# A four-layer Mamba scan with cross-attention: the next block's first steps prepared in one order with the MLP

## The diff under test

- The loop now runs three times and the last block is written out behind it. Steps -2 and -1 of a block are no longer at the start of its own iteration: for the first block they stand ahead of the loop, for the others they are dealt into the attention and MLP part of the block before. `NEXT_AT` says after which MLP job which slots of them come, on TensorE, ScalarE and VectorE alike.
- The MLP's jobs have one order, `MLP_ORDER`, in which the first "down" comes after 12 "up" and not after 16. They take five PSUM banks in turn, banks 0 to 4, and not eight; banks 5 to 7 are left to the preparation.
- The four row loads of `hT` have a semaphore each, and a row's load is issued once its four output tiles are read. The first layer's weights are loaded during the attention. W2 is loaded later than W1, with a semaphore of its own; some tiles lie elsewhere in the arena, so that none of this collides.
- In the prefix the tables and banks are new: `out0`, `out1` and `xp` are issued in parts, each `xi` and `z` in a slot of its own, and the norm earlier by a slot or two.

The tile views, the names of the semaphores and the tables `PRE_ACT` and `PRE_BANK` are left out here, as is the old `PRE_DVE`.

```diff
-PRE_PE = {0: [("dxT1", 0)], 2: [("dxT2", 0)], 3: [("yt3", -1)], 4: [("dxT3", 0), ("out0", -1)], 5: [("out1", -1)],
-          8: [("ms", 1)], 12: [("xi0", 1), ("xi1", 1)], 13: [("xi2", 1)], 15: [("xi3", 1)], 16: [("yt0", 0)],
-          18: [("z0", 1), ("z1", 1)], 20: [("z2", 1), ("z3", 1)], 21: [("xp", 1)], 22: [("yt1", 0)],
-          24: [("bT", 1), ("dt0", 1)], 26: [("dt1", 1)], 27: [("yt2", 0)], 28: [("dt2", 1)], 29: [("dxT0", 1)],
-          30: [("dt3", 1)]}
+PRE_PE = {0: [("out0.0", -1), ("out0.1", -1)], 1: [("out0.2", -1)], 2: [("out1.0", -1), ("out1.1", -1)],
+          3: [("yt3", -1), ("out1.2", -1)], 4: [("out0.3", -1), ("out1.3", -1)], 5: [("dxT1", 0)], 7: [("ms", 1)],
+          9: [("dxT2", 0)], 10: [("xi0", 1)], 11: [("xi1", 1)], 13: [("dxT3", 0), ("xi2", 1)], 14: [("xi3", 1)],
+          15: [("z0", 1)], 16: [("z1", 1)], 17: [("yt0", 0), ("z2", 1)], 18: [("z3", 1)], 20: [("xp.0", 1), ("xp.1", 1)],
+          21: [("xp.2", 1), ("xp.3", 1)], 22: [("yt1", 0)], 23: [("bT", 1), ("dt0", 1)], 25: [("dt1", 1)], 27: [("dt2", 1)],
+          28: [("yt2", 0)], 30: [("dxT0", 1), ("dt3", 1)]}
...
+PRE_DVE = {1: [("less3", 0), ("ndt3", 0)], 3: [("gate3", -1)], 5: [("res0", -1), ("res1", -1)],
+           9: [("norm0", 1), ("norm1", 1)], 11: [("tap00", 1), ("tap01", 1), ("tap02", 1)],
+           13: [("tap10", 1), ("tap11", 1), ("tap12", 1)], 15: [("tap20", 1), ("tap21", 1), ("tap22", 1)],
+           17: [("tap30", 1), ("tap31", 1), ("tap32", 1)], 19: [("gate0", 0)], 23: [("gate1", 0)], 25: [("q0", 1)],
+           27: [("less0", 1), ("ndt0", 1), ("q1", 1)], 29: [("less1", 1), ("ndt1", 1), ("gate2", 0), ("q2", 1)],
+           31: [("less2", 1), ("ndt2", 1), ("q3", 1)]}
+PRE_POOL = {6: [("dtx2", 0)], 10: [("dtx3", 0)], 28: [("dtx0", 1)], 31: [("dtx1", 1)]}
...
+MLP_ORDER = ([("up", 0, f) for f in range(8)] + [("up", 1, f) for f in range(4)] + [("down", 0, r) for r in range(4)]
+             + [("up", 1, f) for f in range(4, 8)] + [("up", 2, f) for f in range(8)] + [("down", 1, r) for r in range(4)]
+             + [("up", 3, f) for f in range(8)] + [("down", 2, r) for r in range(4)] + [("down", 3, r) for r in range(4)])
+NEXT_AT = {("up", 1, 7): range(0, 26)}
+NEXT_AT.update({("up", 2, f): range(26 + f, 27 + f) for f in range(8)})
+NEXT_AT.update({("down", 1, r): range(34 + 2 * r, 36 + 2 * r) for r in range(3)})
+NEXT_AT.update({("up", 3, f): range(38 + f, 39 + f) for f in range(2, 8)})
+NEXT_AT.update({("down", 2, r): range(46 + 2 * r, 48 + 2 * r) for r in range(4)})
+NEXT_AT.update({("down", 3, r): range(54 + 2 * r, 56 + 2 * r) for r in range(3)})
+NEXT_AT[("down", 3, 3)] = range(60, 64)
...
+    def of(self, each, c=0):
+
+        return self.bk * each + (self.shift * each + c)
...
-        for b in range(SLOTS):
-            last += [("up", b, f) for f in range(8)]
-            if b:
-                last += [("down", b - 1, r) for r in range(4)]
-        last += [("down", SLOTS - 1, r) for r in range(4)]
+        eight = len(jobs) + len(last)
+        last += MLP_ORDER
         jobs, ends = jobs + last, ends + last
         ended = {j: i for i, j in enumerate(ends)}
         bank_of, turn_of, on_bank = {}, {}, [0] * 8
         for i, j in enumerate(jobs):
-            k = i % 4 if i < four else (i - four) % 8
+            k = i % 4 if i < four else (i - four) % 8 if i < eight else (i - eight) % 5
...
+        def await_all_reads(eng, bk, banks):
+
+            for k in banks:
+                eng.wait_ge(aread[k], bk * on_bank[k] + (on_bank[k] + 1))
...
-            with eng.Fori(0, BLOCKS) as bk:
-                ph = Phase(MAIN_STEPS, SLOTS, PRE_STEPS, bk)
-                begin(ph)
-                for n in range(-2, MAIN_STEPS + 1):
+            first = Phase(MAIN_STEPS, SLOTS, PRE_STEPS, 0)
+            begin(first)
+            for n in (-2, -1):
+                body(first, n)
+
+            def block_of(ph, then):
+                for n in range(MAIN_STEPS + 1):
                     body(ph, n)
-                attend(ph)
+                attend(ph, then)
+
+            with eng.Fori(0, BLOCKS - 1) as bk:
+                block_of(Phase(MAIN_STEPS, SLOTS, PRE_STEPS, bk), Phase(MAIN_STEPS, SLOTS, PRE_STEPS, bk, 1))
+            block_of(Phase(MAIN_STEPS, SLOTS, PRE_STEPS, BLOCKS - 1), None)
+
+        def prepare(body, then, j):
+
+            for v in NEXT_AT.get(j, ()) if then else ():
+                body(then, v // UNITS - 2, [v % UNITS])
...
                     if full in ("out0", "out0.0"):
                         pe.wait_ge(opw_loaded, ph.layers(m) * 16)
+                        await_read_of(pe, ph, m, "yt2")
+                    if c == 0 and KI - 1 in parts:
...
+                for j in MLP_ORDER:
+                    b, f = j[1:]
+                    if j[0] == "up":
+                        if f == 0:
+                            pe.wait_ge(asc.sem, asc.upto(bk, f"yb{b}1"))
+                        product(bk, j, [(w1_s[:, k, f * P:(f + 1) * P], yna[:, b, k, :]) for k in range(KD)])
+                    else:
+                        if j == ("down", 0, 0):
+                            pe.wait_ge(w2_loaded, bk * 16 + 16)
+                        down(b, f)
+                    if then and j == ("up", 1, 7):
+                        await_all_reads(pe, bk, (5, 6, 7))
+                    if then and j == ("down", 3, 3):
+                        await_all_reads(pe, bk, range(5))
+                    prepare(body, then, j)
...
-                        act.wait_ge(*((h_loaded, ph.bk * 64 + 64) if ph.main() else (head_read, 2 * HALVES * KD)))
+                        act.wait_ge(*((h_loaded[0], ph.of(16, 16)) if ph.main() else (head_read, 2 * HALVES * KD)))
+                    elif ph.main() and m < ph.slots:
+                        act.wait_ge(h_loaded[m], ph.of(16, 16))
+                        await_done(act, ph, m - 1, "z3")
...
-                    if b > 1:
-                        await_job(act, bk, ("down", b - 2, 3))
-                    for f in range(8):
-                        from_bank(bk, ("up", b, f), hid[:, b % 2, f, :], ACT.Gelu, bias=b1_v[:, f:f + 1])
+                shifted(2, yna, ln3_b, "yn")
+                shifted(3, yna, ln3_b, "yn")
+                for j in MLP_ORDER:
+                    b, f = j[1:]
+                    if j[0] == "up":
+                        if b > 1 and f == 0:
+                            await_job(act, bk, ("down", b - 2, 3))
+                        from_bank(bk, j, hid[:, b % 2, f, :], ACT.Gelu, bias=b1_v[:, f:f + 1])
+                    if then and j in (("up", 1, 7), ("up", 3, 7)):
+                        nc.scalar.preload_act_table_set(LOG_EXP)
+                    if then and j == ("down", 3, 3):
+                        await_job(act, bk, j)
+                    prepare(body, then, j)
...
+                for j in MLP_ORDER:
+                    b, r = j[1:]
+                    if j[0] == "down":
                         dve.wait_ge(stored[r % 2], bk * 128 + (b * 2 + r // 2) * 16 + 16)
                         await_job(dve, bk, j)
                         nc.vector.tensor_tensor(otile[:, r % 2, :], abank(j)[:, 0:D], b2_s, ALU.add).then_inc(read_sem(j), 1)
+                    prepare(body, then, j)
...
+                if then:
+                    body(then, -2)
+                    body(then, -1)
...
-                for dst, src in ((wp_s, wp), (w1_s, w1), (w2_s, w2)):
+                for dst, src in ((wp_s, wp), (w1_s, w1)):
                     sp.dma_start(dst, src.rearrange("(k p) m -> p k m", p=P)).then_inc(aw_loaded, 16)
                 sp.dma_start(b2_s, b2[0, :].partition_broadcast(P)).then_inc(aw_loaded, 16)
+                sp.wait_ge(av.sem, av.upto(bk, "kbd31"))
+                sp.dma_start(w2_s, w2.rearrange("(k p) m -> p k m", p=P)).then_inc(w2_loaded, 16)
+                if then:
+                    await_job(sp, bk, ("q", 3, 1))
+                    load_first_layer()
                 for b in range(SLOTS):
                     for r in range(4):
                         await_read(sp, bk, ("down", b, r))
-                        sp.dma_start(out[bass.ds(bk * SLOTS + b, 1), r * P:(r + 1) * P, :]
+                        sp.dma_start(out[bass.ds(ph.of(SLOTS, b), 1), r * P:(r + 1) * P, :]
                                      .rearrange("a t d -> t (a d)"), otile[:, r % 2, :]).then_inc(stored[r % 2], 16)
+                    if then:
+                        if b == 3:
+                            for i in range(2):
+                                sp.wait_ge(stored[i], bk * 128 + 144)
+                                sp.sem_inc(passed, 1)
+                        load_rows(then, b)
+                        if b == 0:
+                            body(then, -2)
+                        if b == 2:
+                            body(then, -1)
```

(108 more changed lines are left out.)

79 lines of the change are left out of this document (30 added, 49 removed), and 14 rows, old and new, of tables (PRE_ACT, PRE_DVE).

## What the kernel has to compute

```python
p = silu(ctx @ pre_w1) @ pre_w2
h = concatenate([p, x], axis=1)
for l in range(4):                       # mamba_block, 512 inner channels, 16 states
    xi, z = split(rmsnorm(h) @ in_proj_w[l].T)
    xi = silu(causal_conv4(xi) + conv_b)
    dt, Bm, Cm = split(xi @ x_proj_w[l].T)
    dt = softplus(dt @ dtp_w.T + dtp_b)
    # for every token: state = exp(dt * A) * state + dt * Bm * xi ; y = sum(state * Cm)
    h = h + ((y + xi * Dp) * silu(z)) @ out_proj_w[l].T
x = rmsnorm(h)[:, 64:, :]
x = x + attention(layernorm(x), layernorm(ctx), 16 heads) @ Wproj + bproj
x = x + gelu(layernorm(x) @ W1 + b1) @ W2 + b2      # W1: 256 x 1024
```

## Baseline

| | |
|---|---|
| median of 3 launches | 9292.01 us (9291.34 to 9292.15) |
| the profiled execution, its own time | 9290.75 us |
| its span | 9289.0 us |
| TensorE matmul, busy | 7675.6 us (83%) |
| VectorE busy | 7458.2 us (80%) |
| ScalarE busy | 5985.2 us (64%) |
| GpSimd busy | 6247.2 us (67%) |

### Its profile

The page is one execution under the profiler, slowest core; times in us unless marked ns, Lnnn a source line. Parts: engine busy times, 40 slices in busy tenths (PEclk is TensorE's granted clock), DMA queues, the critical chain, the costliest instruction groups (busy, mean ns, idle before and its releaser), DMA issues.

```text
span 9289.0 us, 188877 instructions
## 1 busy us (share of the span) xinstructions
PE 7675.6 (83%) x67360; PEld 5165.0 (56%) x67360; DVE 7458.2 (80%) x7782; ACT 5985.2 (64%) x9288; POOL 6247.2 (67%) x3268
## 2 busy tenths in 40 slices
PE   7788688888888788888888788888889788888889
PEld 4555455555553455555554455555554455555554
DVE  5777589999986399999985499999984599999983
ACT  5666477777764477777763477777763577777753
POOL 4777477877772277777771377778771477777761
PEclk8888899999999899999999899999999899999999
DMA  1111111111110111111110111111110111111110
GB/s 59 48 44 41 43 41 43 44 54 49 41 42 12 46 44 47 55 41 44 40 42 14 44 57 45 44 40 44 53 41 5 60 44 41 44 45 57 40 35 10
DMA packets 133365, 390.63 MB, mean 42 GB/s; under 512 B 49580, under 2 KB 78188, under 8 KB 95552
## 3 DMA queue, kind: packets, MB, share of 16 engines
q1 hardware_dynamic: 132416, 378.25, 11.6%
HBM read 364.97 MB, written 13.24 MB: 41 GB/s over the span
## 4 chain that ended last, share of the span: by engine, by line
POOL 48%; issue 31%; PE 7%; ACT 1%; POOLq 1%; DVE 1%; DMA 0%; SPq 0%; DVEq 0%; ACTq 0%
POOL arena L1362 42%; PE ps L597 3%; POOL arena L1383 3%; PE ps L737 2%; POOL arena L1371 2%; POOL arena L1401 2%; POOLq L1358 0%; PE ps L533 0%; PE ps L538 0%; DMA arena<-kept 0%; PE ps L544 0%; PE ps L659 0%; PE ps L734 0%; PE ps L571 0%; POOLq L338 0%
## 5 line engine op out<-in xcount | busy, mean ns | idle before, releaser
L1362 POOL TENSOR_TENSOR arena<-arena 128x1024 f32<-128x1024 f32 x2304 | 5430.5, 2362 | 1489.5 <-DVE arena L1095 1451.6
L1095 DVE TENSOR_TENSOR_SCAN arena<-arena,ps 128x512 f32<-128x512 f32 x4608 | 5491.3, 1255 | 687.6 <-PE ps L480 485.8
L788 ACT ACTIVATE arena<-arena,rate 128x512 f32<-128x512 f32 (+1 forms) x4608 | 3120.6, 714 | 1049.3 <-DVE arena L1095 1043.6
L497 PEld LDWEIGHTS ps<-csts,arena 128*128 128x128 f32 x18432 | 2154.3, 144 | 575.6 <-issue 481.4
L497 PE MATMUL ps<-csts,arena 128*128 128x128 f32 x18432 | 2403.1, 279 | 17.7 <-POOL arena L1362 17.6
L480 PE MATMUL ps<-arena 32*128 32x128 f32 x36864 | 1393.7, 289 | 897.8 <-DVE arena L1095 886.2
L480 PEld LDWEIGHTS ps<-arena 32*128 32x128 f32 x36864 | 1165.9, 190 | 1165.6 <-DVE arena L1095 1058.8
L533 PE MATMUL ps<-arena 128*128 128x512 f32 x1152 | 685.4, 729 | 250.9 <-DVE arena L1105 184.7
L1383 POOL TENSOR_TENSOR arena<-arena 128x512 f32<-128x512 f32 x288 | 370.1, 1285 | 734.4 <-DVE arena L1140 720.7
L538 PE MATMUL ps<-arena 128*128 128x512 f32 x1152 | 598.2, 637 | 20.3 <-DVE arena L1140 13.9
L571 PE MATMUL ps<-arena 128*128 128x512 f32 x1152 | 552.5, 606 | 0.9 <-DVE arena L1145 0.9
(11 more groups left out here) (108 smaller groups left out, 7592.7 us busy)
## 6 DMA issues: line engine op xcount, KB each, us to landing
arena<-c_rows SPq DMA_DIRECT2D x288, 1024.0 KB, 4.7
arena<-ip_x SPq DMA_DIRECT2D x20, 512.0 KB, 3.7
arena<-ip_z SPq DMA_DIRECT2D x20, 512.0 KB, 4.0
arena<-op_w SPq DMA_DIRECT2D x20, 512.0 KB, 3.8
hT<-xT SPq DMA_DIRECT2D x16, 512.0 KB, 5.2
arena<-w SPq DMA_DIRECT2D x8, 1024.0 KB, 6.4
out<-arena SPq DMA_DIRECT2D x64, 128.0 KB, 1.7
arena<-xp_w SPq DMA_DIRECT2D x20, 160.0 KB, 2.4
```

The lines of the kernel that those rows point to most:

```text
L497: i = nc.tensor.matmul(acc[:, b * P:(b + 1) * P], hs[:, place(n, v) + s, b * P:(b + 1) * P], eye, start=False, stop=(v + 1) % CU == 0 and ...
L788: nc.scalar.activation(o, i, ACT.Exp, scale=rate[:, ph.layer(n), g:g + 1]).then_inc(decay.sem, 1)
L1095: nc.vector.tensor_tensor_scan(hs[:, place(n, v) + g % 2, :], dA[:, g % RING, :], quad[:, g % Q::Q], init[:, n % 2, g:g + 1] if ph.main() ...
L1362: nc.gpsimd.tensor_tensor(hs[:, a:a + 2, :], hs[:, a:a + 2, :], Crep[:, 2 * pair:2 * pair + 2, :], ALU.mult).then_inc(prod.sem, 1)
```

## A guess before measuring

The prediction took the MLP at a block's end as bound by TensorE, with the next block's preparation running alone after it. Block ends 122 us plus prefix 56 us made 178 us saved: 9114 us, range 9060 to 9190 us.

## Measured

The edit saved 2.4% of the run time.

| | before | after |
|---|---|---|
| median | 9292.08 us (9291.34 to 9294.2) | 9069.1 us (9065.32 to 9073.56) |
| ratio | | 0.976, 95% interval 0.9743 to 0.9777 |
| span of the profiled execution | 9289.0 us | 9071.8 us |
| TensorE matmul busy | 7675.6 us | 7627.8 us |
| VectorE busy | 7458.2 us | 7458.0 us |

The change is 223 us faster, 2.4%. The work is the same: VectorE's busy time differs by 0.2 us. In the kernel after, L1145 is the scan, L1411 the product with C, L632 and L769, L772 are the MLP's matmuls, L1377 writes its tile, L882 squares the loaded row, L560 is the norm sum.

A forecast was written before the change was run, and what follows sets the result against it.

The forecast's parts named there:

- The block ends: Between blocks: 42 of the 82.8 us from last MLP tile to first scan stay, 41 saved, three times: 122 us.
- TensorE's own work: Next block's preparation folded into the MLP: 14 units of four instructions, 24 us, plus about 5 for bT, dt, dxT: 29 us.
- 3 us behind the last tile: Block end: 3 us added from the last MLP tile to the next block's first scan.
- 10 us of waits: Block end: TensorE, in fixed order, waits 10 us for the row's load, two norm chains with table loads and the silu.
- The way to the other side: One fixed order makes TensorE wait at most dealt jobs: MLP 90 us longer in three blocks, prefix gains nothing, 9315 us; slower 0.04.
- wait for the row's load: Block end: the row's load named among the things TensorE waits for, within the 10 us of waits.
- The five banks: MLP: five banks cost nothing, because ScalarE empties an "up" bank well within the time of making one.
- The prefix: Prefix steps: single jobs per slot give back about a quarter of 26 us VectorE idle, 7 us in 8 steps: 56 us.
- the clumps of matmuls: Prefix: VectorE's 26 us a step idle before scans is mostly where a clump of jobs holds TensorE's queue.

## Review

### Why the prediction was right on the block ends and too low on the prefix

**The main cause.** The kernel is 223 us faster for two reasons of equal size. With the new block ends alone (all prefix tables as before) it took 9179.8 us, 112 us less than 9292.1; the new prefix tables give the other 111 us. At the block ends a chain of short jobs now runs under the MLP; in the prefix TensorE's in-order queue no longer holds back the inputs of the scans, which the runs below show for about three quarters of that part (77 of 105 us in the traces).

**The block ends: right.** The prediction said that a gap of 82.8 us between a block's last MLP tile and the next block's first scan shrinks by 41 us, because only TensorE's own work (29 us), 3 us behind the last tile and 10 us of waits stay. The passages fell by 39.1, 39.1 and 41.5 us, 119.7 us in all against 122 predicted. The MLP grew by 34 us, and 8.2 us stay behind it. In the 150 us around the MLP TensorE is idle for 5.9 us; ahead of the change the MLP's last 117 us had 1.3. So the waits were overrated (about 5 us for 10) and the remainder behind the last tile underrated (8.2 us for 3), while TensorE's own work came out as said (29.5 us for 29: the 34.1 us of growth less 4.6 more of idle time). The two errors are of opposite sign and cancel, so the closeness of the sum is in part luck. The way to the other side, an MLP that stretches by 90 us, did not come.

With the whole preparation put behind the MLP again and all else kept, the kernel took 9153.8 us, 85 us more, and TensorE was idle for 25 of the chain's 67 us. This shows that the overlap carries two thirds of the gain, 26 of 39 us a passage, and the early loads with the other loop form one third, 13 us. Which of these last two it is was not separated; before the change 12.7 us passed from the last tile until the loaded row was squared.

**A detail that was wrong.** The prediction had TensorE wait for the row's load. The load was issued at 2925.2 us and had landed at 2928.8 us, and the squaring at 2932.6 us began right behind ScalarE's own work: a Gelu, then a table load of 1.28 us. The one long wait of TensorE there, 3.15 us, spans the end of this Gelu, the table load and the squaring. The Trainium skill, "ScalarE: Activation LUTs", section "What ACT_TABLE_LOAD costs", puts the load at 1283 ns and a switch of tables at 2.66 us with its drain. The trace has the 1.28 us; from the end of the Gelu (2931.29 us) to the squaring it shows 1.31 us, so at this place the measurement is half of the page's total.

**The five banks: right.** They were said to cost nothing. The last block, which prepares nothing but has the new MLP order and five banks, took 287.7 us for attention and MLP instead of 286.1, 1.6 us more.

**The prefix: the direction was right, the size was the step that failed.** The prediction gave back a quarter of VectorE's 26 us of idle time a step, 7 us, 56 us in all. Measured: the idle time fell to 12 us, the step from 121.1 to 106.2 us, and the prefix tables are worth 111 us. So about half of the idle time came back and not a quarter. A share was guessed where the trace could have been read by slot. The row that was cited for "mostly where a clump of jobs holds TensorE's queue" does not show that either: it puts 109.9 of the 151.6 us down to "issue" and 41.4 to the inputs of the scans. Three pairs of slots took 11.2, 9.8 and 11.0 us where most took 6 to 7.5, and the table says what lies there. Each was put back alone:

- `out0` and `out1` in one piece in slot 4 (before, they lay in slots 4 and 5): TensorE is held 7.13 us, that pair of slots takes 10.5 us instead of 6.0, and the kernel 9108.1 us, 39 us more. 9.4 of them are in the passage from the prefix to the first block. In its trace 37 us lie ahead of block 0's first scan.
- `dxT0` one slot earlier and `ndt0` one job later: TensorE stands 4.89 us for GpSimd's `dtx0`, and the kernel took 9105.8 us, 37 us more, of which 27 lie ahead of block 0's first scan in its trace. `ndt0` was done 5 us before GpSimd came to `dtx0` (519.44 and 524.49 us); what held `dtx0` up were GpSimd's products in its own order. So in this trace the slot of `dxT0` makes the wait; the place of `ndt0` was not tried alone.
- two `z` pairs and the whole `xp` in neighbouring slots: 9095.9 us, 27 us more, of which 13 lie ahead of block 0's first scan. The same pairs farther apart: 9086.3 us, 17 us more, but none of it ahead of block 0's first scan.

The medians add up to 103 of 111 us, but that is not proof that all is found: in the traces the three make 77 of 105 us ahead of block 0, and 10.4 of 14.7 us of a step. The other some 10 us of the second and of the third lie in the passages from block to block, which no prefix table serves.

The prediction named only the clumps of matmuls; the second cause, a transpose placed too close behind the job that feeds it, is no clump at all and has a quarter of the gain in the traces, a third by the medians. The waits of the kernel before had it, in 200 to 900 us, and it was not priced:

```profile
PE ps L559 <- POOL arena L1383: 36.8, 20, 4.3
```

(TensorE's `dxT` for GpSimd's `dtx`: us in total, times, the longest.)

**Why a wait costs so much here.** TensorE takes its instructions in the order written, and the scan's inputs and the sums stand behind the clump or the waiting transpose. In the kernel with `out` in one piece the inputs of two following groups of scans start 10.4 us apart, while a group lasts 4.55 us. VectorE runs dry, and then ScalarE and GpSimd, which wait for its scans, do so too: in 200 to 900 us of the kernel before ScalarE's decays waited 141.7 us for them and GpSimd 153.5 us. The Trainium skill, "TensorE: Matmul & The Clock Gate", section "The mechanism", states that matmuls are strict first in, first out, and that only weight loads are pulled ahead; the trace with `dxT0` a slot earlier agrees, since no matmul of the sums passes the transpose during its wait of 4.89 us.

**The clock does not explain the clumps, but it is a part of the transpose's price.** In the window of 200 to 900 us the granted clock rose from 0.89 to 0.93, so a faster clock was a rival for the prefix. The rows, in this order: the kernel before, the change, `out` in one piece, `z` and `xp` back to back, `dxT0` a slot earlier; the number ahead of the last two is the clock:

```profile
200.00:900.00 700.00, 561.76 (x5162) 401.91 (x5161) 540.18 (x556) 447.14 (x686) 519.90 (x416) 0.89 0.13 43
200.00:900.00 700.00, 607.34 (x5861) 433.15 (x5860) 612.30 (x625) 494.53 (x773) 598.96 (x479) 0.93 0.15 50
200.00:900.00 700.00, 594.03 (x5615) 422.51 (x5615) 592.69 (x608) 481.37 (x750) 572.57 (x459) 0.93 0.15 50
200.00:900.00 700.00, 595.89 (x5718) 425.42 (x5717) 599.51 (x615) 488.97 (x760) 583.73 (x467) 0.94 0.15 50
200.00:900.00 700.00, 592.55 (x5659) 421.43 (x5657) 591.71 (x608) 480.29 (x749) 573.71 (x458) 0.92 0.15 50
```

With `z` and `xp` back to back it was 0.94 and with `out` in one piece 0.93, and both were slower than the change at 0.93. With `dxT0` a slot earlier the wait costs clock too: behind the wait of 4.89 us the granted clock was 0.50, the level of 1.2 GHz, and the sums and inputs that follow took 4.0 us instead of 2.2. So about 1.8 us of the delay there come with the clock (an estimate from these four durations). In all eight steps of that trace such a wait, of 4.3 to 5.2 us, was followed by 4 us at 0.50 to 0.62; the kernel before has seven of 2.7 to 4.3 us in its prefix, followed by 0.50 to 0.66. For the part of the prefix that is not assigned the clock stays a rival: with all prefix tables as before it was 0.89, with any one part put back 0.92 to 0.95.

**What stays open.** By the medians 8 of the 111 us of the prefix are not assigned, by the traces 28 of the 105 us ahead of block 0. The new places of `dxT1` to `dxT3`, `dtx2` and `dtx3`, of the norm and of `xi` were not tried alone. The prefix now has its first scan 9.9 us later (101.1 us for 91.2). With the `z` in pairs again, spread or side by side, it came at 95.3 and 97.2 us, so 4 to 6 us of this come with the new places of `z` and `xp`; the rest no run changed alone.

### What to carry to other kernels

Where one engine is the limit of a stage and the next stage starts with a chain of short jobs, lay that chain among the jobs of the first on all engines in one order. What it costs is the limiting engine's own work and a few microseconds of waits: here 34 us in the MLP and 8 us behind it, for a gap of 82.

In a steady loop on in-order queues, average the time of each slot and look at the slots that stick out before guessing a share. Here a clump of 7.1 us of matmuls cost 4.1 us a step, and a transpose placed one slot too early behind its producer cost nearly as much, 3.8 us, a part of it at the lower clock behind TensorE's wait. When parts are put back one at a time, compare the stage itself in the traces and not only the kernels' times: here 10 of the 37 us lay in a stage that the edit did not touch.

### What the runs showed of the hardware that was not expected

A table load of ScalarE between a Gelu and a Square took 1.28 us with the next instruction 0.02 us behind it. This is the rule here: 301 of the 315 table loads in the trace of the changed kernel have less than 0.1 us of idle time on either side.

A wait of TensorE of 4.3 to 5.2 us in the prefix was followed by about 4 us in which the granted clock was 0.50 to 0.62, in eight of eight steps, so the work behind such a wait was slower as well.

The passages from block to block, which no edit of the prefix touches, took 327.0 to 333.3 us in the change and in the five kernels with an edited prefix. Where the last MLP tile came 321 us after the last scan, the granted clock over the passage was 0.979; where it came after 323.5 us, it was 0.971 to 0.974. What makes the one or the other is not known.

The two kernels with `z` in pairs were 17 us slower with the pairs and `xp` spread and 27 us slower with them side by side, but their ranges overlap (9074.4 to 9091.6, and 9085.3 to 9100.0). The kernel before spread over 3 us in its own four launches and over 11.5 us in the seven beside the first of these.
